# Product keys with a smaller pick, another order on VectorE, and outer products that stream 96 columns

## The edit

`pick` leaves out candidates that a place can't hold: the best sum is always candidate 0, places 1 to 3 look at candidates 1 to 14, places 4 to 7 at candidates 1 to 19, in two instructions each. `top_sums` is split in two, and its first half, `top_keys`' halves and two steps of ScalarE stand elsewhere in the order. ScalarE loads the table for Gelu right after the exponentials. Each outer product streams the high parts of its own token and of the next two; what it writes for those two is overwritten by their own products.

```diff
-FOLDS = 4
+FOLDS = 5
+PICKS = (((1, 4), 15), ((4, TOPK), 20))
+PICK_LEFT = 10
+STREAM = 3
...
-                                mm = e.matmul(k.psum[half, O0 + n // 16, (n % 16) * 2 * HI:(n % 16 + 1) * 2 * HI], onehot[half, a, :, n],
-                                              rows[half, :, :, a * OW + n], start=True, stop=True)
+                                at = n % 16
+                                wide = min(STREAM, 16 - at)
+                                mm = e.matmul(k.psum[half, O0 + n // 16, at * 2 * HI:(at + wide) * 2 * HI], onehot[half, a, :, n],
+                                              rows[half, :, :, a * OW + n:a * OW + n + wide].rearrange("p s j n -> p n s j"),
+                                              start=True, stop=True)
...
                     e.activation(ex[:, :, :], shifted[:, :, :], ACT.Exp).then_inc(ex_ready, 1)
+                    e.preload_act_table(ACT.Gelu)
...
                 normalise(0)
+                sims_out(0)
                 normalise(1)
-                sims_out(0)
...
                 def keys(p):
 
                     wait(e, topf_ready, 2 * p + 2)
-                    wait(e, picked, p)
+                    wait(e, expert_i_ready, 2 * p)
...
-                    e.tensor_tensor(hit[:, :, :, :].rearrange("p c k h -> p c (k h)"), number[:, :, :],
-                                    across(posf[:, :, :].rearrange("p k h -> p (k h)"), CAND), ALU.is_equal).then_inc(hit_ready, 1)
...
+                    for (k0, k1), end in PICKS:
+                        e.tensor_tensor(hit[:, 1:end, k0:k1, :].rearrange("p c k h -> p c (k h)"), number[:, 1:end, k0 * 2 * PH:k1 * 2 * PH],
+                                        across(posf[:, k0:k1, :].rearrange("p k h -> p (k h)"), end - 1), ALU.is_equal).then_inc(hit_ready, 1)
+                    wait(e, hit_ready, len(PICKS) * (p + 1))
+                    for (k0, k1), end in PICKS:
+                        e.tensor_tensor(hit[:, 1:end, k0:k1, :], hit[:, 1:end, k0:k1, :],
+                                        cand_key[:, 1:end, :].unsqueeze(2).broadcast_to([128, end - 1, k1 - k0, 2 * PH]), ALU.mult).then_inc(picked, 1)
+                    wait(e, picked, len(PICKS) * (p + 1))
+                    for (k0, k1), end in PICKS:
+                        e.tensor_tensor(hit[:, 1:end - PICK_LEFT, k0:k1, :], hit[:, 1:end - PICK_LEFT, k0:k1, :],
+                                        hit[:, PICK_LEFT + 1:end, k0:k1, :], ALU.add).then_inc(folded, 1)
+                    n, left = len(PICKS), PICK_LEFT
                     while left > 2:
+                        wait(e, folded, FOLDS * p + n)
                         half = left // 2
...
                 def experts(p):
 
+                    expert_of = expert_i[:, :].rearrange("p (h k) -> p k h", k=TOPK)
+                    e.tensor_copy(expert_of[:, 0, :], cand_key[:, 0, :]).then_inc(expert_i_ready, 1)
...
-                top_keys(1)
+                top_keys(1, 0)
                 low_part(0)
                 for p in range(PAIRS):
                     share_rows(p)
                     one_hot(p, 0)
+                    if p == 0:
+                        top_keys(1, 1)
                     one_hot(p, 1)
                     if not last(p):
                         top_numbers(p + 1, 0)
+                        top_sums(p + 1)
                     join(p, 0, 0)
                     if not last(p):
                         top_numbers(p + 1, 1)
                     join(p, 0, 1)
                     if not last(p):
-                        top_sums(p + 1)
+                        top_positions(p + 1)
                     join(p, 1, 0)
```

More of the change, by code:

```diff
@@ L1817, in positions @@
                     wait(e, pos_ready, p + 1)
-                    wait(e, hit_ready, p)
+                    wait(e, hit_ready, len(PICKS) * p)
                     e.activation(posf[:, :, :].rearrange("p b a -> p a b"), pos[:, :, :], ACT.Copy).then_inc(posf_ready, 1)
@@ L1948, in _, with top_keys @@
                 e.wait_ge(bn, 5)
-                def top_keys(p):
-                    wait(e, a_used, sim_use(p) + 2)
-                    wait(e, cand_ready, p)
+                def top_keys(p, t):
+                    wait(e, a_used, sim_use(p) + t + 1)
+                    if t == 0:
+                        wait(e, cand_ready, p)
                     e.sem_inc(settled, 1)
[L1955 to L1960, removed]
+                    for w in range(2):
+                        for h in range(PH):
+                            g = (w * PH + h) * NK
+                            i = e.max(tops[:, w, t * PH + h, :], sims[:, t, g:g + NK])
+                    if t == 1:
+                        i.then_inc(tops_ready, 1)
                 def top_numbers(p, t):
@@ L1981, in top_sums, with top_positions @@
                     i.then_inc(best_ready, 1)
+                def top_positions(p):
                     wait(e, best_ready, p + 1)
@@ L1995, in pick @@
                     wait(e, cand_key_ready, p + 1)
-                    e.tensor_tensor(hit[:, :, :, :].rearrange("p c k h -> p c (k h)"), number[:, :, :],
-                                    across(posf[:, :, :].rearrange("p k h -> p (k h)"), CAND), ALU.is_equal).then_inc(hit_ready, 1)
-                    wait(e, hit_ready, p + 1)
-                    e.tensor_tensor(hit[:, :, :, :], hit[:, :, :, :],
-                                    cand_key[:, :, :].unsqueeze(2).broadcast_to([128, CAND, TOPK, 2 * PH]), ALU.mult).then_inc(picked, 1)
@@ L2001, in pick @@
-                    wait(e, picked, p + 1)
-                    n, left = 0, CAND
+                    for (k0, k1), end in PICKS:
[5 more added lines that the diff above has]
+                                        cand_key[:, 1:end, :].unsqueeze(2).broadcast_to([128, end - 1, k1 - k0, 2 * PH]), ALU.mult).then_inc(picked, 1)
@@ L2003, in pick @@
+                    wait(e, picked, len(PICKS) * (p + 1))
[3 more added lines that the diff above has]
+                    n, left = len(PICKS), PICK_LEFT
                     while left > 2:
+                        wait(e, folded, FOLDS * p + n)
                         half = left // 2
-                        e.tensor_tensor(hit[:, 0:half, :, :], hit[:, 0:half, :, :], hit[:, left - half:left, :, :], ALU.add).then_inc(folded, 1)
+                        e.tensor_tensor(hit[:, 1:1 + half, 1:TOPK, :], hit[:, 1:1 + half, 1:TOPK, :],
+                                        hit[:, 1 + left - half:1 + left, 1:TOPK, :], ALU.add).then_inc(folded, 1)
@@ L2006, in pick @@
                         left -= half
                         n += 1
-                        wait(e, folded, FOLDS * p + n)
                 def experts(p):
+                    expert_of = expert_i[:, :].rearrange("p (h k) -> p k h", k=TOPK)
+                    e.tensor_copy(expert_of[:, 0, :], cand_key[:, 0, :]).then_inc(expert_i_ready, 1)
                     wait(e, folded, FOLDS * (p + 1))
-                    e.tensor_tensor(expert_i[:, :].rearrange("p (h k) -> p k h", k=TOPK), hit[:, 0, :, :], hit[:, 1, :, :],
+                    e.tensor_tensor(expert_of[:, 1:TOPK, :], hit[:, 1, 1:TOPK, :], hit[:, 2, 1:TOPK, :],
@@ L2014, in experts @@
                                     ALU.add).then_inc(expert_i_ready, 1)
-                    wait(e, expert_i_ready, p + 1)
+                    wait(e, expert_i_ready, 2 * (p + 1))
                     wait(e, split_ready, p)
@@ L2059, in join @@
                                     high_part_of[:, q, :, :], ALU.add).then_inc(joined, 1)
-                top_keys(0)
+                top_keys(0, 0)
+                top_keys(0, 1)
                 top_numbers(0, 0)
@@ L2064, in _ @@
                 top_sums(0)
+                top_positions(0)
                 e.wait_ge(low_made, 1)
@@ L2088, in _ @@
                     if not last(p, 2):
-                        top_keys(p + 2)
+                        top_keys(p + 2, 0)
+                        top_keys(p + 2, 1)
                     if not last(p):
```

## What the kernel has to compute

```python
def _L1_ffn_ref(inputs, gamma, beta, w_q, keys, key_in, key_out):
    TOPK = 8
    ...
    xn = (x - mu) * jax.lax.rsqrt(var + BN_EPS) * gamma + beta
    q = (xn @ w_q.T).reshape(b, n, 2, h, kd).transpose(2, 0, 1, 3, 4)
    sim = jnp.einsum('pbnhd,hkpd->pbnhk', q, keys)
    s, i = jax.lax.top_k(sim, k)
    sx, sy = (s[0], s[1])
    ix, iy = (i[0], i[1])
    all_scores = (sx[..., :, None] + sy[..., None, :]).reshape(b, n, h, k * k)
    all_idx = (ix[..., :, None] * nk + iy[..., None, :]).reshape(b, n, h, k * k)
    scores, pk = jax.lax.top_k(all_scores, k)
    idx = jnp.take_along_axis(all_idx, pk, axis=-1)
    w_down = key_in[idx]
    w_up = key_out[idx]
    o = jnp.einsum('bnd,bnhkd->bnhk', inputs, w_down)
    o = jax.nn.gelu(o, approximate=False) * jax.nn.softmax(scores, axis=-1)
    return jnp.einsum('bnhk,bnhkd->bnd', o, w_up)
```

## Baseline

| | |
|---|---|
| median of three runs | 1373.81 us (1367.88 to 1375.77) |
| the profiled execution | 1373.56 us, span 1371.8 us |
| granted clock of TensorE, mean | 0.805 |
| busy share: TensorE, VectorE, ScalarE, GpSimd | 79%, 78%, 46%, 38% |
| outer products, 4,096 in both stages | 261.5 us busy |
| VectorE in 650 to 700 us, inside the first product-key stage | 47.12 of 50 us busy |

### Profiler output for the unedited kernel

How to read it: one execution, slowest core, us unless ns; L and a number is a source line. 1 busy time by engine, 2 the same in 40 slices (tenths; PEclk the granted TensorE clock), 3 DMA queues, 4 the chain that set the end, 5 groups by cost and what they waited for, 6 DMA issues and landing times. The chain is left out here.

```text
span 1371.8 us, 25973 instructions
## 1 busy us (share of the span) xinstructions
PE 1088.8 (79%) x8921; PEld 730.9 (53%) x8921; DVE 1072.5 (78%) x3603; ACT 631.6 (46%) x1048; POOL 524.5 (38%) x459
## 2 busy tenths in 40 slices
PE   6579995788887998543999998866666549999987
PEld 2246762233334774212888878812222148887887
DVE  4649986766617996858999998369999599999981
ACT  4356765144455776433333433165555423444330
POOL 1238994000013995210223222119999113222221
PEclk9789996599998999766666677688999866677775
DMA  7000004213100000000000000000000000000001
GB/s 195 1 0 1 0 1 120 66 31 43 25 1 1 1 1 0 0 0 1 3 2 3 2 2 2 1 0 1 0 0 0 0 1 2 2 2 2 2 2 32
DMA packets 29363, 18.90 MB, mean 14 GB/s; under 512 B 2859, under 2 KB 28220, under 8 KB 29244
## 3 DMA queue, kind: packets, MB, share of 16 engines
q1 hardware_dynamic: 26072, 14.74, 5.1%
q10 hardware_dynamic: 3172, 2.62, 0.6%
HBM read 12.96 MB, written 4.19 MB: 13 GB/s over the span
## 5 line engine op out<-in xcount | busy, mean ns | idle before, releaser
L1739 PE MATMUL psum<-rows,onehot 64*64 64x32 f16 x4096 | 261.5, 296 | 29.6 <-DVE onehot L2045 29.6
L1739 PEld LDWEIGHTS psum<-rows,onehot 64*64 64x64 f16 x4096 | 259.6, 219 | 32.8 <-DVE onehot L2045 32.5
L600 POOL TENSOR_TENSOR hl<-h,hcut 128x512 fp32r<-128x512 f32 x128 | 183.3, 1465 | 47.2 <-DVE hcut L130 47.2
L1920 POOL TENSOR_TENSOR WG<-WG,G 128x1024 f32<-128x1024 f32 x32 | 75.6, 2364 | 246.0 <-DVE WG L2057 246.0
L1433 POOL TENSOR_TENSOR Bu<-Bs,dtu 128x512 f32<-128x512 f32 x64 | 133.9, 2119 | 6.1 <-ACT Bs L1542 5.0
L1844 ACT ACTIVATE high_part_of<-psum 128x512 f32<-128x512 f32 x64 | 38.3, 598 | 206.2 <-PE psum L1739 206.2
L992 ACT ACTIVATE P<-psum 128x1024 f32<-128x1024 f32 x64 | 65.5, 1024 | 100.7 <-PE psum L1039 100.7
L130 DVE TENSOR_SCALAR hcut<-h 128x512 uint32<-128x512 uint32 x128 | 110.1, 901 | 0.0
L680 ACT ACTIVATE h<-psum,smallT 128x512 f32<-128x512 f32 x128 | 85.1, 687 | 38.7 <-PE psum L138 38.6
L1144 DVE TENSOR_REDUCE m<-psum 128x2 f32<-128x512 f32 x128 | 81.2, 684 | 24.1 <-PE psum L1018 21.8
L1598 DVE TENSOR_TENSOR_SCAN h<-Ab,Bu 128x512 f32<-128x512 f32 x64 | 94.9, 1482 | 2.8 <-POOL Bu L1433 2.2
(11 more groups left out here) (295 smaller groups left out, 2311.5 us busy)
## 6 DMA issues: line engine op xcount, KB each, us to landing
slots<-attention_parts SPq DMA_DIRECT2D x32, 96.0 KB
attention_parts<-parts ACTq DMA_DIRECT2D x18, 128.0 KB, 3.7
slots<-attention_parts SPq DMA_DIRECT2D x32, 64.0 KB
xin<-in_L_attn_a_x_dram SPq DMA_DIRECT2D x4, 256.0 KB, 4.3
w<-in_L_ffn_w_dram SPq DMA_DIRECT2D x1, 1024.0 KB, 5.4
key_out<-in_L_ffn_key_out_dram SPq DMA_DIRECT2D x2, 512.0 KB
slots<-attention_parts SPq DMA_DIRECT2D x32, 32.0 KB
out_dram<-xout SPq DMA_DIRECT2D x4, 256.0 KB, 2.7
```

The source lines that it names most:

```text
L600: e.tensor_tensor(hl[:, x % 4, s, :], h[:, x % 4, s, :], hcut[:, x % 4, s, :], ALU.subtract).then_inc(low_ready, 1)
L1739: mm = e.matmul(k.psum[half, O0 + n // 16, (n % 16) * 2 * HI:(n % 16 + 1) * 2 * HI], onehot[half, a, :, n], rows[half, :, :, a * OW + n], ...
L1920: e.tensor_tensor(WG[:, :, half], WG[:, :, half], G[:, p % 2, :, half], ALU.mult).then_inc(wg_ready, 1)
```

## Timing with the edit

The kernel now needs 5.8% more time.

The changed kernel takes 1452.15 us, the median of four runs (1451.24 to 1452.88); the kernel before took 1373.86 us in the runs beside it. The ratio is 1.0577, with a 95% interval of 1.0544 to 1.061: it is slower by 78 us.

What follows compares the result with a forecast made beforehand. The prediction took VectorE and TensorE as both nearly always busy in the product-key stages' ring. Gains of 8 us over 16 pairs, 6 us at the tails and 2 us from earlier steps sum to 16 us: 1358 us, range 1342 to 1370.

Steps and rivals of the forecast that it cites:

- So their pace is set by starting them and not by columns, and 96 columns instead of 32 should fit: Outer products of the product-key stages: 256 a pair stay at 16.3 us, 64 ns each, despite 96 columns.
- The comparison with the output products: Support for the wide stream: output products stream 128 columns at 60 ns each, with the clock at 1.00 there.
- The clock stays up through the outer products: Product-key stages: TensorE's granted clock was expected to stay up while outer products stream 96 columns.
- the 6 us forecast for the output products of the last pair in each stage: Tails of the two product-key stages: the kept clock saves some 3 us a stage, 6 us in all.
- 44 in 5.32 us: Last pair's output products before the change, at clock 0.50, set against 65 in 3.87 us; basis of the tail gain.
- A pick shorter by 0.2 to 0.4 us a pair: VectorE's pick in the ring: smaller comparison, product and folds, less an added copy, save 0.2 to 0.4 us a pair.
- an earlier start of it worth 0.2: New order starts the pick at most 0.7 us earlier but delays the first join and GpSimd; 0.2 us credited.
- 2 us from the head of the stages: Earlier table load and first copy were to give 2 us.
- 1.34 was forecast: VectorE's pick: comparison and product, each 1,888 elements in two instructions, were to take 1.34 us each.
- 0.5 forecast: Ring of token-tile pairs: smaller pick and earlier start together save about 0.5 us a pair, 8 us for 16 pairs.
- The other side, 1439 us if the clock falls and the two halves' products don't overlap: Outer products: 96 columns at 1.2 GHz take 80 ns for 64, adding 4.1 us a pair; no separate chance given.

## Afterwards

### Why the prediction was wrong

The change did three things: it made the pick smaller, put VectorE's and ScalarE's steps in another order, and let each outer product stream 96 columns instead of 32, so that TensorE's clock might stay up. The forecast was 1358 us from 1373.81; the kernel took 1452.15.

**The main cause.** The 32 columns of a token in `rows`, which an outer product streams, lie 256 bytes apart, and TensorE reads 96 such columns slowly at either granted clock: 22 and 26 products started in 2 us at 1.00, 28 and 24 at about 0.50. The 256 products of a pair of tiles took 23.14 us with 96 columns and 16.34 with 32. With the same 96 columns read as neighbours they took 14.36 us and the kernel 1342.9 us; with the stream alone put back to 32 columns it took 1353.1. So the wide spread stream is the whole loss: 99 us (1452.2 less 1353.1), against 16 pairs times 6.8 us, 109 us, that the products themselves lengthened. The time from one pair's products to the next pair's took up nearly all of it: 35.8 us in the mean, against 29.7 with the stream put back. VectorE's joins wait for these products, and their idle time rose from 40.1 to 112.2 us.

The Trainium skill, in "SBUF — State Buffer", section "Specifications (TRN2)", says of the memory's 16-byte lines "need ≥2 hits per line for full bandwidth; each cross to a new line pays a penalty". The runs agree as to which gaps cost: 4 bytes apart, with four elements in 16 bytes, the products took 14.47 us, nearly as fast as neighbours with 14.36; 64 bytes apart, each element in a line of its own, they took 20.26. They also show a further step, to 23.14 us in the changed kernel, where the columns lie 256 bytes apart; its pattern differs from that run's in more than the distance, so what this step comes from is open.

**"So their pace is set by starting them and not by columns, and 96 columns instead of 32 should fit": the step that failed.** The evidence was that the products kept 64 ns at a clock of 0.50 and at 0.77. That shows that the array's clock doesn't set the pace, but not that starting does; the slow read of 96 columns kept its pace at both clocks too. The comparison with the output products, 128 columns in 60 ns each, was no evidence either: they read the tile `WG` as neighbours, and the outer products don't read `rows` so. The run with 96 neighbouring columns started a product every 56 ns, below the 64 ns that were taken for the cost of a start. In the single starts of the trace of the changed kernel, the next two products (one a half, started together) come 190 ns after two of 96 columns, 129 after 64 and 64 after 32, some 2 ns a column. With 64 columns in nearly every product they came 140 ns after 64 and 87 after 32, so 2 ns a column is no full rule. What set the 64 ns a product (127 for two) of before stays open: 64 ns for two after 32 columns shows that neither starting nor reading 32 spread columns needs so long. Each product also loads 64 columns of `onehot`, 128 bytes apart by the code, in every one of these kernels; no run changed that load.

**The clock stays up through the outer products: failed.** The forecast named no row that shows a wide stream keeping it. It fell from 1.00 to 0.50 in the changed kernel as before, and also where 96 neighbouring columns were read. So nothing came of the 6 us forecast for the output products of the last pair in each stage: they took 6.74 and 5.75 us, against 5.30 and 6.69 before, and 5.98 and 6.01 with the stream put back. The 6 us were too much besides. "44 in 5.32 us" was read from a window that ends before these products do and holds other matmuls too; at the 3.84 us of the other pairs there were 4.3 us to gain in the two stages together.

**A pick shorter by 0.2 to 0.4 us a pair, an earlier start of it worth 0.2, and 2 us from the head of the stages: right in kind, too small.** The pick's comparison, product and folds went from 1.49, 1.49 and 1.94 us to 1.21, 1.21 and 1.63, with a copy of 0.18 more, about 0.7 us less. Two comparisons that don't depend on each other took 1.21 us together, where 1.34 was forecast from rows of single instructions and of dependent ones; that their independence is the reason is not tested. With the stream put back to 32 columns the time from pair to pair shortened by 0.9 us in the mean (207.7 us for seven in the first stage, from 214.1), against 0.5 forecast. The head of each stage, from the first statistics to the first outer product, went from 41.9 us to 37.9 and 36.9 in the two stages. Seven such times and one head a stage add up to some 22 us; the whole kernel gained 20, from 1373.2 to 1353.1, where these terms had 10.

**The other side, 1439 us if the clock falls and the two halves' products don't overlap: near the measured time by luck, for another reason.** The clock fell, but the products were no faster in the stretches at 1.00. And the halves do overlap: the 80 ns for a product were an estimate for one half after the other at 1.2 GHz, and 96 neighbouring columns took 56 while the clock was 0.50.

### What to carry to other kernels

Before widening a stream, look at how far apart its columns lie in memory, and compare it only with matmuls that read at the same distance: at 256 bytes 96 columns cost 23.14 us where neighbours cost 14.36. A pace that doesn't follow the clock is not thereby one of issue; a slow read looks the same, and reading neighbours in the same instruction tells them apart in one run. Put several ideas in one change only if each can be timed alone: here 20 us of gain lay under 99 us of loss. The run that read neighbours took 1342.9 us, 10 us less than with 32 spread columns, though it streams three times as many: a layout of `rows` in which a token's 32 columns are neighbours may be worth more than any wide stream. What VectorE would pay to write such rows, no run shows.

### What the runs showed of the hardware

- The distance between the elements of a moving operand set the pace of these 64-row products: 14.36 us for 256 of them as neighbours, 14.47 at 4 bytes, 20.26 at 64, 23.14 at 256 (there in another pattern as well), at granted clocks of 1.00 and 0.50 alike. Before, with 32 columns 256 bytes apart, they took 16.34 us, more than 96 neighbouring columns.
- Streams of 96 columns, in 14 of 16 products, did not keep the clock: it went from 1.00 to 0.50 during the outer products, read 256 bytes apart or as neighbours, though TensorE was busy in the whole stretch.
- Two products on different halves of rows and columns overlap: 56 ns each at a clock of 0.50, for 96 neighbouring columns. One after the other they would take some 86 ns each, by an estimate from matmuls of 512 columns in the same trace, which start 229 ns apart at a clock of 1.00.
